# LSTM tiles in another order, and attention in slots of a longer pipeline

### Which function is being tuned?

```python
h = relu(einsum('ts,bsh->bth', adj, x @ Wg0 + bg0))
h = relu(einsum('ts,bsh->bth', adj, h @ Wg1 + bg1))
for p in (1, 2, 3, 4):                    # LSTM over windows of p nodes
    nw = 128 // p
    wins = h[:, :nw * p].reshape(64 * nw, p, 128)
    last = lstm_last(Wih[p-1], Whh[p-1], bih[p-1], bhh[p-1], wins)   # gates i, f, g, o
    h = h.at[:, arange(nw) * p + p - 1].set(last)
x = layernorm(x + h)
q, k, v = heads(x @ W)                    # 4 heads of 32
attn = softmax(q @ k.T / sqrt(32) + where(adj == 0, -inf, 0))
return layernorm(x + attn @ v)
```

### Which lines change?

The order of the LSTM steps is a written list in which the tiles of a lane pair start at different steps; tiles 4 and 5 of p = 2 move into the plain stage (22 steps, then 34 mixed). Slots run from -10 instead of -8, a step of p > 1 that isn't a tile's first may hold one slot among its input products and one among its state products, and attention runs alone from slot 31 instead of 38. The pieces of a group's work each get a slot of their own (`at_slot`): h_sum at -10 (GpSimd) and -9 (its transposes), moments -8, rstd -7, shift -6, x1 -5, x1 transposed -4, its high and low parts -3, k -2, q -1, v +1, all relative to the group's first slot. q, v and the spread k have two buffers instead of three, as has out_tile; with attention alone, the transposes have one bank of their own (5) and the weighting one (1), where two of each took turns.

```diff
+    PLAIN = [(2, 0, 0), (2, 1, 1), (2, 0, 0), (2, 1, 1), (2, 2, 0), (3, 0, 1), (2, 2, 0), (3, 0, 1),
+             (3, 1, 0), (3, 0, 1), (3, 1, 0), (2, 3, 1), (3, 1, 0), (2, 3, 1),
+             (2, 4, 0), (4, 0, 1), (2, 4, 0), (4, 0, 1), (2, 5, 0), (4, 0, 1), (2, 5, 0), (4, 0, 1)]
+    MIXED = [[(3, 2, 0), (3, 3, 1)] * 3 + [(2, 6, 0), (4, 1, 1)] * 2 + [(2, 7, 0), (4, 1, 1)] * 2,
+             [(3, 4, 0), (3, 5, 1)] * 3 + [(3, 6, 0), (4, 2, 1)] * 3 + [(3, 7, 0), (4, 2, 1)],
+             [(3, 7, 0), (3, 7, 0)] + [(4, 3, 1)] * 4]
...
-        def probt_bank(j):
-            return 5 + 2 * (j % 2) if full_banks(j + 2) else 0
-
-        def weighed_bank(j):
-            return 6 if full_banks(j + 3) and j % 2 else 1
+        def probt_bank(n):
+            return 5 if full_banks(n) else GROUP
...
+        def at_slot(n, shift):
+
+            g = (n + shift) // GB
+            return g if (n + shift) % GB == 0 and 0 <= g < NG else None
...
         @block.scalar
...
-            for s in steps[PLAIN_STEPS:]:
-                if not s.slots:
-                    tanh_of_cell(s.before)
-                for i, n in enumerate(s.slots):
+            for s in steps[len(PLAIN):]:
+                n = s.slots[0]
+                if n is not None:
+                    group_out(n - 1)
+                    transposed_out(n)
+                tanh_of_cell(s.before)
+                if n is not None:
                     exponential(n - 1)
-                    group_out(n)
-                    if i == 0:
-                        tanh_of_cell(s.before)
-                    transposed_out(n - 2)
+                if not s.first and s.slots[1] is not None:
+                    n = s.slots[1]
+                    group_out(n - 1)
+                    exponential(n - 1)
+                    transposed_out(n)
                 for gate in FIRST_STEP if s.first else LATER_STEP:
                     activate(s, gate)
...
         @block.vector
...
+            for s in steps[len(PLAIN):]:
+                state_of(s.before)
+                n = s.slots[0]
+                if n is not None:
+                    early_part(n)
+                    attention_part(n)
                     scores_part(n)
-                    if i == 0:
-                        state_of(s.before)
-                    group_part(n)
+                    late_part(n)
+                n = None if s.first else s.slots[1]
+                if n is not None:
+                    early_part(n)
+                    attention_part(n)
                 cell_of(s)
+                if n is not None:
+                    scores_part(n)
+                    late_part(n)
...
         @block.tensor
...
-                for gate in LATER_STEP[:2]:
+                for gate in (GATE_F, GATE_I):
                     dst, hi, lo = whh(gate)
                     nc.tensor.matmul(dst, hi, x_hi, start=False, stop=False)
                     nc.tensor.matmul(dst, lo, x_hi, start=False, stop=False)
+                if n is not None:
+                    transposed(n)
                 pe.wait_ge(state_lo_made, s.lane_done)
-                for gate in LATER_STEP[:2]:
+                for gate in (GATE_F, GATE_I):
                     dst, hi, lo = whh(gate)
                     nc.tensor.matmul(dst, hi, x_lo, start=False, stop=True).then_inc(gate_made[gate], 1)
-                for gate in LATER_STEP[2:]:
-                    dst, hi, lo = whh(gate)
-                    product(dst, hi, lo, x_hi, x_lo, False, True).then_inc(gate_made[gate], 1)
+                if n is not None:
+                    weighed(n)
+                dst, hi, lo = whh(GATE_G)
+                product(dst, hi, lo, x_hi, x_lo, False, True).then_inc(gate_made[GATE_G], 1)
+                if n is not None:
+                    scores(n)
+                dst, hi, lo = whh(GATE_O)
+                product(dst, hi, lo, x_hi, x_lo, False, True).then_inc(gate_made[GATE_O], 1)
+                if n is not None:
+                    group_product(n)
...
+            def lstm_products(s):
+                n = s.slots[0] if s.slots else None
+                parts = [[transposed], [weighed], [scores], [group_product]]
+                if s.first and s.p == SKIPS:
+                    parts = [[transposed, weighed, scores], [group_product], [], []]
...
-            for n in range(ALONE_FROM, LAST_SLOT + 1):
+            for n in range(ALONE_FROM, LAST_SLOT):
...
+                transposed(n)
+                weighed(n)
+                scores(n)
                 group_product(n)
-                scores(n)
-                if full_banks(n):
-                    transposed(n)
-                    weighed(n)
-                else:
-                    weighed(n)
-                    transposed(n)
```

More of the change, by code:

```diff
@@ L53, in gnn_lstm_attention @@
         s.data_done = None
[L55 to L68, removed]
+    PLAIN = [(2, 0, 0), (2, 1, 1), (2, 0, 0), (2, 1, 1), (2, 2, 0), (3, 0, 1), (2, 2, 0), (3, 0, 1),
[4 more added lines that the diff above has]
+             [(3, 7, 0), (3, 7, 0)] + [(4, 3, 1)] * 4]
+    steps, step_done = [], {}
     forgets = 0
@@ L73, in gnn_lstm_attention @@
     bank_count[GATES_HIGH, GATE_F] = 0
[L74 to L89, removed]
-            else:
[L91 to L95, removed]
+    for p, tile, lane in PLAIN + [entry for stretch in MIXED for entry in stretch]:
+        k = sum((p, tile, n) in step_done for n in range(p))
+        done = NG + len(steps) + 1
+        forgets += k > 0
+        s = Step(p, tile, k, lane, tile * TILE_GRAPHS[p] * T, done, forgets)
+        s.at = GATES_LOW if lane == 1 and len(steps) < len(PLAIN) else GATES_HIGH
+        s.bank_free = {gate: bank_count[s.at, gate] for gate in (FIRST_STEP if s.first else LATER_STEP)}
+        for gate in FIRST_STEP if s.first else LATER_STEP:
+            bank_count[s.at, gate] = forgets if gate == GATE_F else done
+        s.lane_done = lane_done[lane]
+        lane_done[lane] = done
+        if p == 2:
+            s.data_done = 2 * tile + 2
+        elif p == 3:
+            s.data_done = step_done[2, tile, 1]
+        else:
+            s.data_done = max(step_done[3, 2 * tile + n, 2] for n in (0, 1))
+        s.before = steps[-1] if steps else None
+        step_done[p, tile, k] = done
+        steps.append(s)
@@ L96, in gnn_lstm_attention @@
     ALL_STEPS, ALL_FORGETS = NG + len(steps), forgets
-    PLAIN_STEPS = sum(len(unit_steps[u]) for u in range(FIRST_MIXED))
-    PLAIN_DONE, PLAIN_FORGETS = steps[PLAIN_STEPS - 1].done, steps[PLAIN_STEPS - 1].forgets
+    PLAIN_DONE, PLAIN_FORGETS = steps[len(PLAIN) - 1].done, steps[len(PLAIN) - 1].forgets
     QUARTER_DONE = [step_done[4, q, 3] for q in range(QUARTERS)]
-    FIRST_SLOT, LAST_SLOT = -2 * GB, GB * (NG + 2) - 1
-    FULL_BANKS_FROM = 40
-    MIXED_SLOTS = ((3, 5, -8, 8), (5, 7, 8, 24), (7, 9, 24, 38))
@@ L105, in gnn_lstm_attention @@
[L105 to L109, removed]
-            past += weight
[L111 to L114, removed]
+    QUARTER_GROUPS = NG // QUARTERS
@@ new lines, in gnn_lstm_attention @@
+    HEAD = 10
+    FIRST_SLOT, LAST_SLOT = -HEAD, B + 4
+    given, at = FIRST_SLOT, len(PLAIN)
+    for stretch, upto in zip(MIXED, (16 - HEAD, 32 - HEAD, 31)):
+        halves = []
+        for s in steps[at:at + len(stretch)]:
+            halves += [(s, 3 * COLS[s.p])] if s.first else [(s, 4 * COLS[s.p]), (s, 4 * COLS[s.p])]
+        n0, total, past = given, sum(weight for _, weight in halves), 0
+        for s, weight in halves:
+            past += weight
+            here = n0 + (2 * past * (upto - n0) + total) // (2 * total)
+            assert given <= here <= given + 1
+            s.slots.append(given if here > given else None)
+            given = here
+        at += len(stretch)
@@ L285, in gnn_lstm_attention @@
         last_out = sem("last_out")
-        stored = [sem(f"stored_{n}") for n in "012"]
+        stored = [sem(f"stored_{n}") for n in "01"]
         def need(engine, signal, count):
@@ L374, in _ @@
             sp.wait_ge(h1_lo, NG)
[L375 to L379, removed]
+            for g in range(-3, NG + 3):
+                if group(g + 3):
+                    need(sp, x1_made, g + 2)
+                    sp.dma_start(by_graph(x_res[:, (g + 3) % 2]),
+                                 x[(g + 3) * GB:(g + 4) * GB].rearrange("b t d -> t b d")).then_inc(res_in[(g + 3) % 2], 16)
                 if group(g + 1):
@@ L382, in _ @@
                     sp.wait_ge(cleared, 2 * SKIPS + 1)
-                    need(sp, scores_made, GB * (g - 1))
+                    need(sp, scores_made, GB * g)
                     for h in range(HEADS):
                         rows = of(h, HD)
[L386 to L394, removed]
+                        sp.dma_start(k_exp[rows, (g + 1) % 2, h % 2], k_t[rows]).then_inc(k_spread, 16)
+                if group(g - 3):
+                    if g - 3 != NG - 2:
+                        sp.wait_ge(out_made, min(g - 2, NG - 1))
```

(202 more changed lines are left out.)

234 lines of the change are left out of this document (110 added, 124 removed).

### What does the profiler show before the change?

The page is one execution under the profiler, slowest core; times in us unless marked ns, Lnnn a source line. Parts: engine busy times, 40 slices in busy tenths (PEclk is TensorE's granted clock), DMA queues, the critical chain, the costliest instruction groups (busy, mean ns, idle before and its releaser), DMA issues.

```text
span 648.9 us, 9545 instructions
## 1 busy us (share of the span) xinstructions
PE 550.2 (85%) x3012; PEld 445.4 (69%) x3012; DVE 384.9 (59%) x933; ACT 360.1 (55%) x764; POOL 295.9 (46%) x395
## 2 busy tenths in 40 slices
PE   6999996778996886798888988988977886888894
PEld 4888884577876764586776765767766664666684
DVE  2566688545565454644867554757735454765576
ACT  2677775545554352645665644655634645655573
POOL 0355568533232443423454536356443435655545
PEclk9999999878897787988999988999977987988898
DMA  6311101000000010101010101010110101111111
GB/s 180 96 51 49 33 2 33 0 1 0 1 1 2 0 33 0 33 2 33 1 50 15 36 5 46 12 38 18 34 49 1 48 1 50 50 50 49 34 34 49
DMA packets 33026, 19.76 MB, mean 30 GB/s; under 512 B 1969, under 2 KB 30929, under 8 KB 32977
## 3 DMA queue, kind: packets, MB, share of 16 engines
q1 hardware_dynamic: 32480, 18.82, 10.4%
q10 hardware_dynamic: 496, 0.34, 0.3%
HBM read 10.76 MB, written 4.19 MB: 23 GB/s over the span
## 4 chain that ended last, share of the span: by engine, by line
PE 51%; DVE 16%; POOL 13%; issue 10%; ACT 7%; DMA 1%; SPq 0%; DVEq 0%; POOLq 0%; ACTq 0%
PE bank L802 9%; PE bank L806 7%; PE bank L810 6%; PE bank L807 6%; ACT lstm L524 5%; PE bank L982 5%; PE bank L947 4%; DVE lstm L667 3%; POOL shared L449 3%; PE bank L970 3%; DVE lstm L655 3%; POOL rstd L445 2%; DVE shared L739 2%; PE bank L875 2%; POOL state_lo L410 2%
## 5 line engine op out<-in xcount | busy, mean ns | idle before, releaser
L524 ACT ACTIVATE lstm<-bank,gate_bias 128x512 f32<-128x512 f32 (+1 forms) x252 | 144.3, 638 | 64.1 <-PE bank L835 48.5
L806 PE MATMUL bank<-seq_hi,wih_hi 128*128 128x512 f32 (+1 forms) x252 | 110.6, 439 | 14.7 <-POOL seq_lo L410 8.9
L410 POOL TENSOR_TENSOR state_lo<-lstm,state_hi 128x512 fp32r<-128x512 f32 (+1 forms) x36 | 41.7, 1158 | 145.8 <-DVE state_hi L672 145.8
L410 POOL TENSOR_TENSOR seq_lo<-lstm,seq_hi 128x512 fp32r<-128x512 f32 (+1 forms) x36 | 44.1, 1225 | 137.5 <-DVE seq_hi L672 137.5
L810 PE MATMUL bank<-seq_lo,wih_hi 128*128 128x512 f32 (+1 forms) x252 | 99.4, 395 | 2.3 <-POOL seq_lo L434 2.3
L807 PE MATMUL bank<-seq_hi,wih_lo 128*128 128x512 f32 (+1 forms) x252 | 99.1, 393 | 0.0
L595 ACT ACTIVATE shared<-bank 128x512 f32<-128x512 f32 x64 | 38.1, 596 | 92.8 <-PE bank L970 92.7
L982 PEld LDWEIGHTS bank<-shared 128*128 128x128 f32 x512 | 68.9, 208 | 27.4 <-issue 26.9
L982 PE MATMUL bank<-shared 128*128 128x64 f32 x512 | 71.7, 288 | 18.7 <-DVE shared L732 18.4
L564 ACT ACTIVATE shared<-shared,neg_max 128x128 f32<-128x128 f32 x256 | 81.7, 399 | 9.8 <-DVE neg_max L743 9.8
L655 DVE SCALAR_TENSOR_TENSOR lstm<-lstm 128x512 f32<-128x512 f32 (+1 forms) x72 | 55.5, 771 | 38.7 <-ACT lstm L524 37.9
(11 more groups left out here) (92 smaller groups left out, 997.4 us busy)
## 6 DMA issues: line engine op xcount, KB each, us to landing
shared<-in_x SPq DMA_DIRECT2D x32, 256.0 KB, 3.0
shared<-shared SPq DMA_DIRECT2D x64, 64.0 KB, 2.0
out_x<-shared SPq DMA_DIRECT2D x16, 256.0 KB, 2.2
shared<-in_L_gnn_Wih SPq DMA_DIRECT2D x1, 768.0 KB, 5.0
shared<-in_L_gnn_Whh SPq DMA_DIRECT2D x1, 768.0 KB, 6.8
shared<-in_L_gnn_Wih SPq DMA_DIRECT2D x1, 256.0 KB, 3.0
wqkv<-in_L_gnn_W ACTq DMA_DIRECT2D x1, 192.0 KB, 4.6
w<-in_L_gnn_Wg ACTq DMA_DIRECT2D x1, 64.0 KB, 2.3
```

The lines of the kernel that those rows point to most:

```text
L410: nc.gpsimd.tensor_tensor(lo, shaped(gates[:, s.lane, GATE_I], s.p), hi.bitcast(F32), ALU.subtract).then_inc(state_lo_made, 1)
L524: nc.scalar.activation(gates[:, s.lane, gate, 0:COLS[s.p]], bank[:, s.at + gate, 0:COLS[s.p]], ACT.Tanh, bias=gate_bias[:, n:n + 1], scale ...
L806: nc.tensor.matmul(dst, hi, x_hi, start=start, stop=False)
```

### What were the times without the change?

| | before |
|---|---|
| time, median of 3 | 648.49 us |
| the profiled execution: its own time, its span | 651.66 us, 648.9 us |
| granted TensorE clock, mean | 0.912 |
| busy PE, DVE, ACT, POOL | 550.2, 384.9, 360.1, 295.9 us |
| share of the chain that ended last: PE, DVE, POOL, issue, ACT | 51%, 16%, 13%, 10%, 7% |

### What did the forecast say?

The prediction took TensorE and the waits in its instruction order as the bound. It summed 30 (chain waits) + 3 (residual's sum) + 4 (staggered tiles) + 5 (clock) - 8 (lone slots) = 34 us off 648: 614 us, range 594 to 642.

### What happened to the run time?

The kernel now needs 10.1% less time.

The changed kernel takes 585.69 us (median of 4 runs, 582.04 to 588.88) against 650.69 us for the kernel before (median of 4, 647.88 to 656.36): a ratio of 0.899, 95% interval 0.890 to 0.908. That is 65 us less, where 34 were forecast. The profiled executions took 651.66 and 582.04 us; the latter is the fastest of the changed kernel's four, and the other three had a mean granted clock of 0.959 to 0.969.

What follows compares the result with a forecast made beforehand.

Steps and rivals of the forecast that it cites:

- the term for the clock: Attention alone: shorter pauses bring back clock, 5 us over the 60 us at 0.80 of full; nothing in other stretches.
- The waits for the weighted values, for the residual's sum and for the normalized rows: TensorE's waits in attention's chain: 30 of 42 us counted as gain, plus 3 of 12.5 us for the residual's sum.
- can wait there: Mixed stage: second slot's pieces inside the state's products can wait, so only 30 of 42 us of waits were counted.
- A slot of its own for every step: Attention's group chain: each step a slot ahead of its reader, so 18.4, 8.0, 5.8 and 9.6 us mostly go; 30 counted.
- The 18.4 us wait of the weighting: Mixed stage: TensorE's weighting product waits 18.4 us for VectorE to read the previous one; this should mostly go.
- Staggered LSTM tiles: Plain stage: staggering the LSTM tiles takes out about 4 us.
- The transposes of the residual's sum: Mixed stage: they wait 12.5 us for GpSimd, partly hanging on the quarter's last LSTM step; 3 us counted as gain.
- More slots with attention alone: Last stage: seven more slots without LSTM products to fill waits, single banks and two buffers, charged together at 8 us.
- The strongest way to the other side: Mixed steps: group copies ahead of tanh hold up the recurrent state, giving about 658 us; slower by over 1% 0.08.

### Why was the prediction wrong?

The forecast was 614 us, 594 to 642; the kernel takes 585.7. The direction was right, and so was the kind of gain: fewer waits of TensorE in attention's chain. The step that failed is the term for the clock.

- **Waits against clock.** Apart from the clock, the forecast came to 29 us, and TensorE's idle time fell by 30.7 us (98.7 to 68.0). For the clock it counted 5 us, in the stage with attention alone, and "nothing in the others". The same 3012 products are busy for 37.9 us less (550.2 to 512.3), with the granted clock at 0.976 instead of 0.912; in the mixed stage, where LSTM and attention share TensorE, it went from 0.91 to 0.97. In the two profiled executions that is 37.9 of 68.6 us. The changed kernel's was its fastest execution, the old kernel's lay near its median; at the 0.966 to 0.969 of the two middle executions the same products would take some 5 us more, an estimate from busy time times clock, so about half of the 65 us is clock.
- **That 29 and 30.7 agree is partly luck.** The waits for the weighted values, for the residual's sum and for the normalized rows fell by 52.0 us (58.1 to 6.1), where the forecast counted 33. A wait that it did not have took 21.0 us back: TensorE's transposes of the probabilities, nearly all of it for ScalarE's copy out of the bank that they share with the group's product.
- **That the clock follows the pauses was shown** in the old kernel itself, in its last stage: with 16 unread products put into each of five pauses, four of them of 2.4 us, it went from 647.3 to 639.6 us, a group from 17.0 to 14.2 us, and the clock of 60 us from 0.80 to 1.00. Without them a pause is paid twice: four transposes right behind a pause of 2.41 us take 1.12 us, and 0.66 us where unread products fill it, and the granted clock is 0.50 over the 6 us behind the pause and 0.97 after them. The Trainium skill ("TensorE: Matmul & The Clock Gate", Part 1: The HAM clock gate) says that "the default state is throttled, and activity releases the throttle", and the trace agrees. For the mixed stage no such run was made; there the link is argued from the clock and the waits, which changed together.
- **The main cause** of the shorter time is the new order of attention's pieces on all engines, which takes most pauses of TensorE away, and with them the low clock behind them. With the LSTM's old order and all the rest new the kernel took 585.8 us, so the LSTM's order has no part in it that shows. The place of a step's second slot, whose transposes, weighting, scores and group work now stand between the products of the state, matters most of what was tried. With these four pieces in a row ahead of the state's products, the kernel took 622.3 us, 37 more by medians and 43 by ratios. The profile has 36.3 us of it in the mixed stage, 21.8 as idle time and 14.5 as slower products. The forecast named this place only as a risk ("can wait there"). With the group's product at the front of each slot, right behind GpSimd's normalization as before, it took 597.4 us, 12 to 15 more. How the 65 us divide over the parts of the change is not shown by these: the row is not the old kernel's order, which spread the second slot between the input products, and it moved TensorE alone, so part of its cost can be that the engines no longer fit each other.
- **A slot of its own for every step** was the forecast's reason for the gain, and it holds for only one of the three waits. VectorE's read of the weighted values came to stand a slot ahead of the next weighting. GpSimd's normalization and its sum of the residual stand one slot ahead of TensorE's transposes in both kernels; what changed for them is the place inside the slot, and for the normalization the run with the group's product in front shows it: the waits for the normalized rows, 23.4 us before and 2.0 after, came back at 19.6.
- **The 18.4 us wait of the weighting** did go, to 1.0 us, but not because of a distance that can be changed by itself. With VectorE's read of the weighted values moved back by a slot, the changed kernel took 755.2 us, and 91.1 us of that wait; with it moved forward by a slot in the old kernel, that took 697.7 us, 50 more than without. Moved by itself, that read cost time in either kernel: the distance pays only together with orders of the queues that fit it.
- **Staggered LSTM tiles,** counted at 4 us, are worth nothing that shows: 585.8 us with the LSTM's old order, 585.7 with the new one.
- **The transposes of the residual's sum** were held to hang on the last LSTM step of a quarter, so that 3 of 12.5 us would go. Over the whole span they went from 16.3 to 3.1 us, and to 2.2 with the LSTM's old order, so it was not the staggered tiles that took the wait away. Which part of attention's new order did was not taken apart.
- **More slots with attention alone** were charged at 8 us. No such cost shows: TensorE's idle time in that stage fell from 22.2 to 17.1 us with seven slots more. From the scores of the stage's first graph to the last, the old kernel took 98.9 us for 25 graphs, 4.0 each, and the new one 100.0 us for 32, 3.1 each, with one bank for transposes and one for weighting instead of two of each. The old figure holds the pauses and the low clock behind them, so what slots alone or fewer banks cost by themselves stays open.
- **The strongest way to the other side,** that tanh would come late behind group copies and hold up the state, did not happen: the waits for state_hi, 6.4 us, are all in the plain stage, which has no slots. The new waits for those copies, 18.8 us, are in attention's own transposes, and none of them is over 1.4 us.

### What carries over to other kernels?

Read a wait of TensorE together with the clock behind it: look up how long the same product takes right after the wait and a few us later, and charge both. Where two chains share engines that work in order, put each piece of one between products of the other, and look at where in its slot the reader stands; move the orders of all engines together, since moving VectorE's read alone cost 50 us in one kernel and 170 in the other. If a pause can't be removed, unread products in it are worth a try, if they fit into it: they gave 7.7 us for five pauses, though in the one of 1.15 us they came late and cost time.

### What did the runs show of the hardware?

The granted clock goes between two levels, and a pause of 2.4 us was enough for the low one. In the old kernel's last stage TensorE waits 2.4 us for GpSimd's normalized rows once per group, 16 to 17 us apart. In the 6 us behind such a pause the granted clock is 0.50 (1.2 GHz), and 0.97 over the 10.6 us up to the next. The slow stretch need not begin with the first product: behind the pause that ends at 563.49 us the transposes take 0.66 us, and the slow products begin 1.2 us later. The Trainium skill ("TensorE: Matmul & The Clock Gate", HAM oscillation) describes a loop whose wait for data sends every round back to the low clock; these waits once per group are such a loop, with a mean clock of 0.80 over 60 us.

Pauses of nearly the same sum can go with different clocks. With the group's product last in a slot the kernel idles for 68.0 us, 21.0 of them in waits of up to 1.4 us, at a clock of 0.976; with it first the kernel idles for 71.4 us, 19.6 of them in waits of up to 4.6 us, at 0.957, and its products take 10.7 us more. These are single executions; over four of each the clocks are 0.959 to 0.976 and 0.955 to 0.962.
